# Feed-forward gates moved ahead of the token mixing, and the first attention operands and two engines taken out of the first phase barrier

### What is the reference?

```python
xn = _layernorm(x)
# attention branch: 16 heads of dimension 16, rotary embedding on q and k, softmax(q k^T / 4) v, output projection
x_prev = concatenate([zeros, xn[:, :-1, :]], axis=1)
xr = mu_r * xn + (1 - mu_r) * x_prev
xk = mu_k * xn + (1 - mu_k) * x_prev
r = sigmoid(xr @ W_r.T)
out = r * (square(relu(xk @ W_k.T)) @ W_v.T)
x = x + attention + out          # b_out is part of attention
```

### Which lines change?

In the first phase ScalarE computes both gates directly after the square and the second split, ahead of the scaling for the next mixing; VectorE applies the gates and adds to `x_in` ahead of the next chunk's mixing. The first pair's key and query buffers now lie on SBUF areas that are dead before the phase ends; their rows of ones are set at the program's start, the keys are loaded at the first of the last four steps and the queries at the last one. TensorE and VectorE announce the end of the phase but no longer wait for the others; TensorE waits for its score banks one by one instead. The maxima's small buffers move above the first phase's memory. The two small weight products inside the prelude come two tiles later, and GpSimd sets both rows of ones of the second key buffer.

```diff
@@ -76,6 +76,8 @@
         sb = allocator(keep)
         w_qk = sb("w_qk", [P, DT, 2 * D])
         w_v = sb("w_v", [P, DT, D])
+        sb("keys_rest", [P, S - DT * 3 * D])
+        xn = [sb(f"xn{p}", [P, TT, D]) for p in range(2)]
         wf_r = sb("wf_r", [P, DT, D])
         wf_k = sb("wf_k", [P, DT, D])
         wf_v = sb("wf_v", [P, DT, D])
@@ -84,7 +86,6 @@
         cos_t = sb("cos_t", [P, S])
         sin_t = sb("sin_t", [P, S])
         x_in = [sb(f"x_in{c}", [P, TT, D]) for c in range(NC)]
-        xn = [sb(f"xn{p}", [P, TT, D]) for p in range(2)]
         xn_t = [sb(f"xn_t{p}", [P, DT, CH + 1]) for p in range(2)]
         x_mix = [sb(f"x_mix{p}", [P, 2, DT, CH]) for p in range(2)]
         mu_rest = sb("mu_rest", [P, 2, DT])
@@ -105,15 +106,10 @@
         attn = ExitStack()
         sb = allocator(attn)
         NSTK, NOUT, NP, NST, NMX = 2, 3, 4, 3, 4
-        q_stk = [sb(f"q_stk{j}", [P, S]) for j in range(NSTK)]
-        k_stk = [sb(f"k_stk{j}", [P, S]) for j in range(NSTK)]
+        k_stk, q_stk = zip(*[(sb(f"k_stk{j}", [P, S]), sb(f"q_stk{j}", [P, S])) for j in range(NSTK)])
         v_head = [sb(f"v_head{j}", [P, 2, KT, 2 * HD]) for j in range(NSTK)]
         probs = [sb(f"probs{n}", [P, S]) for n in range(NP)]
         o_rest = [sb(f"o_head{j}", [P, 512]) for j in range(1, NOUT)]
-        max_part = [sb(f"max_part{i}", [P, KT, 4]) for i in range(NOUT)]
-        neg_max = sb("neg_max", [P, KT])
-        neg_hl = sb("neg_hl", [P, 2, KT])
-        neg_t = [sb(f"neg_t{j}", [P, 32]) for j in range(NOUT)]
         FOLD = 64
         mx_copy = [sb(f"mx_copy{i}", [P, 512]) for i in range(4)]
         mx_half = sb("mx_half", [P, 256])
@@ -181,6 +177,11 @@
         v_bias = sb("v_bias", [P, IT])
         row_bc = sb("row_bc", [P, 4, D])
         head_sel = sb("head_sel", [P, 32])
+        assert words[first] + words[keep] <= words[early]
+        max_part = [sb(f"max_part{i}", [P, KT, 4]) for i in range(NOUT)]
+        neg_max = sb("neg_max", [P, KT])
+        neg_hl = sb("neg_hl", [P, 2, KT])
+        neg_t = [sb(f"neg_t{j}", [P, 32]) for j in range(NOUT)]
         early.close()
         early_whole = ExitStack()
         sb = allocator(early_whole)
@@ -204,7 +205,7 @@
         parts_stored = sems("parts_stored", 4)
         kact_ready, gate_ready = sem("kact_ready"), sem("gate_ready")
 
-        ones_set, ones_set_too = sem("ones_set"), sem("ones_set_too")
+        ones_set = sem("ones_set")
         stk_loaded, neg_loaded = sems("stk_loaded", NSTK), sems("neg_loaded", NOUT)
         neg_stored = sems("neg_stored", NOUT)
         st_full, st_free = sems("st_full", NST), sems("st_free", NST)
@@ -332,9 +333,13 @@
 
             return segment != "tail" or c < NC
 
+        def leave_phase(eng):
+
+            eng.drain().then_inc(phase_done, 1)
+
         def end_phase(eng, n):
 
-            eng.drain().then_inc(phase_done, 1)
+            leave_phase(eng)
             eng.wait_ge(phase_done, 5 * n)
 
 
@@ -440,6 +445,14 @@
             load(0, 2)
 
             def step(segment, turn, c):
+                if segment == "tail" and c == 0:
+                    for j in range(4):
+                        sp.wait_ge(parts_stored[j], 16 * NC + OPEN_DMA)
+                    sp.wait_ge(ones_set, 1)
+                    load_keys(0, 0)
+                if segment == "tail" and c == NC - 1:
+                    Banks(sp, ring1, "tail", TURNS).arrived(("t", NC - 1, 1))
+                    load_queries(0, 0)
                 if there(segment, c + 3):
 
                     sp.wait_ge(x_stored[(c + 3) % NC], turn * 16 + (16 * (c > 0) + OPEN_DMA))
@@ -449,11 +462,6 @@
                     sp.wait_ge(lo_ready, turn * (4 * NC) + (4 * c + j + 1 + OPEN))
                     rows = dst[:, bass.ds(turn * D + tile * P, P), c * CH:(c + 1) * CH]
                     sp.dma_start(rows.rearrange("a p t -> p a t"), parts[j][:, :, :]).then_inc(parts_stored[j], 16)
-                if segment == "tail" and c == NC - 1:
-                    sp.wait_ge(gate_ready, B * NC)
-                    for j in range(4):
-                        sp.wait_ge(parts_stored[j], 16 * NC + OPEN_DMA)
-                    load_queries(0, 0)
                 sp.wait_ge(x1_ready, turn * NC + (c + 1))
                 dst = scratch_x[bass.ds(turn * S + c * CH, CH), :]
                 sp.dma_start(dst.rearrange("(t p) d -> p t d", p=P), x_in[c][:, :, :]).then_inc(x_stored[c], 16)
@@ -473,8 +481,6 @@
                             .then_inc(stk_loaded[j], 16)
 
             run_dense(sp, SEG1, step)
-            sp.wait_ge(ones_set, 1)
-            load_keys(0, 0)
             for c in range(NC):
                 sp.wait_ge(x_stored[c], 16 * B + OPEN_DMA)
             for j in range(4):
@@ -495,7 +501,6 @@
                         .then_inc(neg_loaded[i], 16)
 
             sp.wait_ge(ones_set, 2)
-            sp.wait_ge(ones_set_too, 1)
             load_queries(1, 1)
             load_keys(1, 1)
 
@@ -710,11 +715,14 @@
                     by_token(banks, ("fv", c, pair), pair, k_act, wf_v, DT)
 
             run_dense(pe, SEG1, step)
-            end_phase(pe, 1)
-
-
-            for bank in range(NRING):
+            leave_phase(pe)
+
+
+            def bank_empty(bank):
                 pe.wait_ge(free[bank], ring1.used[bank] + OPEN)
+
+            for bank in range(NST, NST + NMX):
+                bank_empty(bank)
 
             def max_scores(turn, u, tile, c):
 
@@ -778,8 +786,8 @@
             for tile in range(KT + AHEAD):
                 for c in range(4):
                     max_scores(0, tile // KT, tile % KT, c)
-                if tile in (KT - 4, KT - 2):
-                    merge_weights((tile - (KT - 4)) // 2)
+                if tile in (KT - 2, KT):
+                    merge_weights((tile - (KT - 2)) // 2)
             pe.wait_ge(w12_free, 2)
 
             def project_out(banks, turn, c):
@@ -820,7 +828,8 @@
                         first_projection()
 
             pe.wait_ge(ones_set, 3)
-            pe.wait_ge(ones_set_too, 1)
+            for bank in range(NST):
+                bank_empty(bank)
             run_units(pe, unit)
             xn_transposes2(Banks(pe, ring3, "head", 0), 0, 0)
             for third in range(3):
@@ -950,14 +959,14 @@
                 banks.was_read(("fk", c, 0))
                 banks.was_read(("fk", c, 1))
                 nc.scalar.activation(k_act[:, :, :], k_act[:, :, :], ACT.Square).then_inc(kact_ready, 1)
+                split_hi(1)
+                gate(0)
+                gate(1)
+                act.drain().then_inc(gate_ready, 1)
                 if there(segment, c + 1):
                     scale_before(turn, c + 1)
-                split_hi(1)
                 split_hi(2)
-                gate(0)
-                gate(1)
                 split_hi(3)
-                act.drain().then_inc(gate_ready, 1)
 
             run_dense(act, SEG1, step)
             end_phase(act, 1)
@@ -1196,7 +1205,6 @@
                     norm(turn, c + 2)
                 if there(segment, c + 1):
                     low_x(banks, turn, c + 1)
-                    mix(banks, turn, c + 1)
 
                 dve.wait_ge(gate_ready, turn * NC + (c + 1))
                 dve.wait_ge(bias_added, turn * NC + (c + 1))
@@ -1209,11 +1217,11 @@
                     dst = x_in[c][:, 2 * pair:2 * pair + 2, :].rearrange("p t d -> p (t d)")
                     v.scalar_tensor_tensor(dst, banks.arrived(item), 0.5, dst, ALU.mult, ALU.add).then_inc(banks.free(item), 1)
                 dve.drain().then_inc(x1_ready, 1)
+                if there(segment, c + 1):
+                    mix(banks, turn, c + 1)
 
             run_dense(dve, SEG1, step)
-            end_phase(dve, 1)
-
-            v.memset(k_stk[1][96:128, :], 1.0).then_inc(ones_set_too, 1)
+            leave_phase(dve)
 
 
             def maxima(turn, g_off, tile, c):
@@ -1447,6 +1455,10 @@
             for n, (lo, whole, hi) in enumerate(((w_qk_lo, w_qk, w_qk_hi), (w_v_lo, w_v, w_v_hi))):
                 pool.wait_ge(w1_hi, n + 1)
                 g_.tensor_tensor(lo[:, :, :].bitcast(F32R), whole[:, :, :], hi[:, :, :], ALU.subtract).then_inc(w1_lo, 1)
+            pool.drain()
+            for row in (32, 96):
+                g_.memset(k_stk[0][row:row + 32, :], 1.0)
+            pool.drain().then_inc(ones_set, 1)
             pool.wait_ge(tables_in, 3 * 16)
 
             def step(segment, turn, c):
@@ -1477,14 +1489,11 @@
                 low(3)
 
             run_dense(pool, SEG1, step)
-            pool.drain()
+            end_phase(pool, 1)
+
+
             for row in (32, 96):
-                g_.memset(k_stk[0][row:row + 32, :], 1.0)
-            pool.drain().then_inc(ones_set, 1)
-            end_phase(pool, 1)
-
-
-            g_.memset(k_stk[1][32:64, :], 1.0)
+                g_.memset(k_stk[1][row:row + 32, :], 1.0)
             pool.drain().then_inc(ones_set, 1)
             for j in range(NSTK):
                 g_.memset(v_head[j][:, :, :, HD:], 1.0)
```

### Where does the old version spend its time?

How to read it: one execution, slowest core, us unless ns; L and a number is a source line. 1 busy time by engine, 2 the same in 40 slices (tenths; PEclk the granted TensorE clock), 3 DMA queues, 4 the chain that set the end, 5 groups by cost and what they waited for, 6 DMA issues and landing times.

```text
span 3511.4 us, 87949 instructions
## 1 busy us (share of the span) xinstructions
PE 3378.7 (96%) x29392; PEld 1815.0 (52%) x29392; DVE 3121.2 (89%) x6136; ACT 2773.2 (79%) x5222; POOL 1612.0 (46%) x2619
## 2 busy tenths in 40 slices
PE   7999799999999999999999999999999998999995
PEld 5777444444444444444444444444444446878885
DVE  7887699999899999999998999999999965878785
ACT  4555199999899998999998999989999995555553
POOL 6888344444344444344443444444444431555544
PEclk9999699999999999999999999999999999999998
DMA  4554411111112111111121111112111121112110
GB/s 152 148 152 137 108 23 25 24 24 25 24 24 37 30 23 25 24 25 24 32 35 25 24 24 25 24 25 37 30 24 24 25 63 38 51 50 72 55 55 24
DMA packets 92187, 159.53 MB, mean 45 GB/s; under 512 B 18624, under 2 KB 54944, under 8 KB 85344
## 3 DMA queue, kind: packets, MB, share of 16 engines
q1 hardware_dynamic: 91744, 153.86, 19.8%
HBM read 93.01 MB, written 60.82 MB: 44 GB/s over the span
## 4 chain that ended last, share of the span: by engine, by line
PE 73%; issue 7%; POOL 5%; DVE 5%; POOLq 3%; ACT 2%; DVEq 2%; DMA 1%; SPq 0%; ACTq 0%
PE psum L749 31%; PE psum L727 21%; PE psum L736 19%; POOLq L1459 3%; POOL r_cos L1460 2%; PE psum L655 1%; POOL r_sin L1458 1%; POOL x_in L1468 1%; POOL parts L1464 1%; DVE psum L1360 1%; DVE stats L1301 1%; ACT xn L1001 1%; ACT z L1001 1%; DVEq L1299 1%; ACT aw_wide L1087 0%
## 5 line engine op out<-in xcount | busy, mean ns | idle before, releaser
L1223 DVE TENSOR_REDUCE max_part<-psum 128x1 f32<-128x512 f32 x3846 | 2350.5, 678 | 91.6 <-PE psum L727 74.6
L972 ACT ACTIVATE probs<-psum 128x512 f32<-128x512 f32 x4096 | 2159.4, 604 | 216.6 <-PE psum L736 208.5
L727 PE MATMUL psum<-k_stk,q_stk 48*128 48x512 f32 x4096 | 1474.5, 455 | 31.2 <-DMA k_stk<-scratch_k 17.6
L736 PE MATMUL psum<-q_stk,k_stk 50*128 50x512 f32 x4096 | 1459.7, 451 | 2.3 <-ACT probs L972 2.3
L749 PE MATMUL psum<-probs,v_head 128*32 128x340 f32 (+3 forms) x16384 | 1210.2, 390 | 0.1
L1495 POOL TENSOR_TENSOR mx_half<-mx_copy 128x256 f32<-128x256 f32 x750 | 378.7, 505 | 1186.2 <-ACT mx_copy L882 1111.6
L727 PEld LDWEIGHTS psum<-k_stk,q_stk 48*128 48x128 f32 x4096 | 658.7, 188 | 498.1 <-issue 444.2
L736 PEld LDWEIGHTS psum<-q_stk,k_stk 50*128 50x128 f32 x4096 | 655.9, 186 | 455.9 <-ACT probs L972 435.5
L749 PEld LDWEIGHTS psum<-probs,v_head 128*32 128x32 f32 x16384 | 378.0, 109 | 489.1 <-issue 465.3
L1499 POOL TENSOR_TENSOR mx_copy<-mx_half,mx_copy 128x256 f32<-128x256 f32 x500 | 297.7, 595 | 73.5 <-issue 0.2
L1497 POOL TENSOR_SCALAR mx_half<-mx_half 128x256 f32<-128x256 f32 x750 | 233.2, 311 | 120.7 <-issue 120.7
(11 more groups left out here) (173 smaller groups left out, 3765.8 us busy)
## 6 DMA issues: line engine op xcount, KB each, us to landing
q_stk<-scratch_q SPq DMA_DIRECT2D x192, 128.0 KB, 4.3
k_stk<-scratch_k SPq DMA_DIRECT2D x192, 128.0 KB, 7.4
scratch_q<-parts SPq DMA_DIRECT2D x32, 512.0 KB, 3.6
scratch_k<-parts SPq DMA_DIRECT2D x32, 512.0 KB, 4.4
scratch_o<-o_head SPq DMA_DIRECT2D x256, 34.0 KB
x_in<-in_x SPq DMA_DIRECT2D x16, 512.0 KB, 3.8
scratch_x<-x_in SPq DMA_DIRECT2D x16, 512.0 KB, 4.5
a_raw<-scratch_o SPq DMA_DIRECT2D x32, 256.0 KB
```

Source lines behind the costliest of these rows:

```text
L727: mm(psum[:, NST + n % NMX, :], q_stk[buffer(u)][rows, q0:q0 + P].bitcast(F32R), k_stk[buffer(u)][rows, k0:k0 + 512].bitcast(F32R), start= ...
L736: mm(psum[:, n % NST, :], k_stk[buffer(j)][rows, kt * P:(kt + 1) * P].bitcast(F32R), q_stk[buffer(j)][rows, q0:q0 + 512].bitcast(F32R), st ...
L972: nc.scalar.activation(probs[kt % NP][:, c * 512:(c + 1) * 512], psum[:, n % NST, :], ACT.Exp, scale=HD ** -0.5).then_inc(st_free[n % NST], 1)
L1223: v.tensor_reduce(max_part[g_off % 3][:, row, chunk:chunk + 1], psum[:, NST + n % NMX, :], AX.X, ALU.max)\
```

### How fast was the old version?

| | |
|---|---|
| median of 3 runs | 3516.2 us (3509.39 to 3516.36) |
| profiled execution, its own time | 3513.2 us |
| its span | 3511.4 us |
| mean granted TensorE clock | 0.977 |
| TensorE matmul (PE) busy | 3378.7 us, 96% |
| VectorE (DVE) busy | 3121.2 us, 89% |
| ScalarE (ACT) busy | 2773.2 us, 79% |
| GpSimd (POOL) busy | 1612.0 us, 46% |

### What was expected?

TensorE was taken to pace the first phase and VectorE's reductions the prelude. 21 us (first phase) + 15.5 (boundary) - 1.5 (weight wait, memsets and key loads) = 35 us of 3516, or about 3480 us, range 3469 to 3492 us.

### Did it help?

The edit saved 1.1% of the run time.

The changed kernel takes 3476.86 us (median of 4 runs, 3472.9 to 3483.08) against 3516.14 us (median of 4 runs, 3509.39 to 3516.36). The ratio is 0.9894, 95% interval 0.9881 to 0.9907: 1.1% faster, 39 us by the medians and 36.4 us by the two profiled spans (3511.4 and 3475.0 us). The forecast was 3480 us with a range of 3469 to 3492 us.

The account below looks back on a forecast made before the run.

Parts of the forecast that it names:

- TensorE's wait for the bank: First phase, 15 of 16 steps: with the gates first, the bank is free before TensorE asks for it; 21 us.
- two reasons for the late bank: First phase: VectorE reaches the bank only after the next mixing (2.73 us) and after ScalarE's gates, behind splits awaiting GpSimd.
- the danger that the prediction gave to the other side: First phase: late mixing delays rotation and GpSimd's chain, 2.7 us in each of 16 steps, about 3544 us; chance slower 0.03.
- its 40.6 us of waiting for ScalarE's split: First phase: GpSimd, almost as full as TensorE, loses most of this wait, so that it can follow.
- The boundary: First phase's end: early operands and no barrier let VectorE go on at once, last sum about 1 us earlier; 15.5 us.
- The step that was mis-sized: Prelude: weights behind the barrier gain perhaps 6 us; 1 us off for a wait at products standing two tiles later.

### Why was the prediction right?

**The main cause.** The kernel became faster because TensorE no longer stops once in every step of the first phase for a PSUM bank that VectorE frees late, and because attention's maxima no longer stand still at the phase's end until their operands are loaded. Up to attention's first exponential this brought 34.8 us, of 36.4 us between the two profiled executions and 39 us between the medians: the first phase's last sum ends 22.9 us earlier (362.8 to 339.9 us), the gap from there to the first maximum fell from 14.6 to 0.2 us, and the prelude became 2.5 us longer (57.2 to 59.6 us): 22.9 + 14.4 - 2.5 = 34.8 us. From there to the end the profiles differ by 1.6 us, less than kernels differ among themselves in which that stage is the same (3067.4 to 3077.6 us). The last 3 us between the medians are within the spread of the runs (3509 to 3516 us before, 3473 to 3483 us after).

**TensorE's wait for the bank.** The prediction said that the early gates free the bank before TensorE asks for it, and counted 21 us for the phase; this step held. It is 22.9 us: steps of 19.72 us instead of 21.17 us (14 x 1.45 = 20.3 us) and 3.1 us in the first step, less about half a microsecond at the last. Three other kernels with this first phase reach its last sum 0.2 to 1.2 us later, so 21.7 to 22.9 us is what the traces bear. TensorE's 18.8 us of waiting for VectorE's sum are gone, and it was busy for 302.5 of 303 us (285.3 us before). With both orders put back and the boundary left new, the kernel took 3502.2 us and its step was 21.17 us again, with 17.8 us of that wait in 14 steps, where the kernel before has 17.7 us.

**That it needs both engines.** The prediction named ScalarE's gates behind the splits and VectorE's mixing ahead of the sum as two reasons for the late bank. With ScalarE's order alone new the step was 20.84 us and the time 3494.1 us; with VectorE's alone new the step was 24.19 us and the time 3546.8 us, slower than before the change. The two reasons do not add up; one stands behind the other. In the kernel before, VectorE was through with the four mixing instructions (2.73 us for all four together) and then stood 2.6 us a step for ScalarE's signal (39.1 us in 15 steps), so the signal came last. With ScalarE's order alone new the signal is early and the mixing is what comes last: VectorE stood 33.1 us there for the scaling, which is now behind the gates. With VectorE's order alone new, the mixing is behind a signal that itself waits for GpSimd's last rotation: VectorE stood 5.38 us for it in one step, and TensorE waited 25.8 us in 12 steps for banks that the late rotation frees. So the danger that the prediction gave to the other side, about 2.7 us a step for a late rotation, is real: this variant lost 3.0 us a step against before. It does not arise in the change as made. There TensorE waited for a rotation only twice, 0.5 us in all, which bears out that nothing of it is asked for before TensorE is through its queries and keys. The prediction also let GpSimd lose most of its 40.6 us of waiting for ScalarE's split: that wait fell to 9.1 us, while the wait for the rotation grew from 13.3 to 20.1 us.

**The boundary.** The prediction took 15.5 us for the start of the maxima, from the gap and a last sum about 1 us earlier. The gap gave 14.4 us. The earlier sum did not come: with the boundary alone changed the last sum ends at 362.8 us, as before. The prediction did not say whether the early loads or the missing barrier pays. With the barrier put back for TensorE and VectorE but the operands loaded early, the kernel took 3482.2 us, and the first exponential came 6.9 us later than after the change (6.3 us counted from the last sum); with no barrier but the operands loaded late it took 3489.9 us, the first exponential came 16.0 us later, and TensorE stood 19.34 us for the keys. No run has the new orders with the whole old boundary; as an estimate from the stages, its first exponential would come at about 340 + 14.6 + 57.2 = 412 us. Against that the early loads alone (406.7 us) bring about 5 us and the missing barrier alone (415.8 us) nothing, while both together (399.8 us) bring 12 us. The early loads are the condition for the rest, and they need free buffers before the phase ends.

**The step that was mis-sized.** The prediction let the second block's weights, which come behind the barrier, gain perhaps 6 us where the maxima gain 15.5, and took 1 us off for a wait in the prelude. Counted, like the maxima's gain, from the first phase's end, they gained 1.8 us: they arrive 36.0 us behind the last sum (375.9 us) against 37.8 us before (400.6 us). The last to arrive at the barrier is SyncE, which waits there for its last stores, the last of them issued at 341.8 us. Waits of the kernel after, 325 to 440 us:

```profile
POOL k_stk L1496 <- SPq L338: 5.8, 1, 5.8
```

GpSimd's memset behind the barrier comes at 347.1 us, 7.2 us behind the last sum, where it was 10.2 us before. That is 3 us gained, but GpSimd then sets two blocks of ones instead of one (3.63 against 1.80 us) ahead of the loads. So the prelude lost 2.5 us, where the prediction took off 1 us for the wait and 0.5 us for memsets and key loads. With the products two tiles earlier, TensorE stood 5.01 instead of 1.30 us for the weights and the prelude grew by another 2.6 us, so the move hides a part of this wait.

**The sum.** 21 + 15.5 - 1.5 = 35 us forecast, 34.8 us found up to the first exponential. That agreement is partly luck: the phase gave 1.9 us more, the boundary 1.1 us less, and the prelude took 1.0 us more than the 1.5 us that were taken off, and these misses cancel.

### What carries over to other kernels?

Where an engine waits for a buffer that another frees late, follow the freeing instruction back through every engine's program order. Here two orders had to change together; one alone brought less than a quarter of the step's gain (0.33 of 1.45 us), the other alone made the step 3.0 us longer. At a barrier between phases, ask first which operand of the next phase arrives last: without the barrier but with late loads TensorE still stood 19.3 us, and only with early loads did leaving out the barrier bring its 6 us. A load that stays behind the barrier becomes the next limit as soon as the phase in front of it starts early.

### What did the runs show of the hardware?

TensorE's granted clock fell at the start of the prelude although the engine had no long stop. Windows of the kernel after (window, length, PE, PEld, DVE, ACT and POOL busy us, granted clock, DMA share, GB/s):

```profile
340.00:342.00 2.00, 0.98 (x2) 0.37 (x2) 1.86 (x4) 0.00 (x0) 1.36 (x2) 1.00 0.51 186
342.00:344.00 2.00, 1.83 (x4) 0.88 (x4) 2.00 (x5) 0.00 (x0) 0.00 (x0) 0.61 1.11 280
344.00:346.00 2.00, 2.00 (x5) 1.01 (x4) 2.00 (x4) 0.00 (x0) 0.00 (x0) 0.50 1.03 290
...
405.00:410.00 5.00, 5.00 (x34) 2.02 (x36) 3.38 (x6) 3.34 (x7) 0.00 (x0) 0.50 0.01 2
410.00:415.00 5.00, 5.00 (x50) 2.00 (x48) 4.26 (x7) 3.96 (x8) 3.65 (x9) 0.93 0.02 5
```

It is at full speed (2.4 GHz) until 342 us and at half (1.2 GHz) from 344 us, and TensorE's longest pause ahead of the fall was 1.87 us (339.0 to 340.9 us). It returns at about 411 us, behind the first exponentials; between 380 and 390 us, around the two products, it was up for a while (0.84 and 0.82). Before the change the same fall came within a stop of 17.6 us. It is thus not the stop that keeps the prelude at half clock: from the first maximum until the clock is back for good, TensorE spent 60 us at half clock before the change and 61 us after it. The Trainium skill ("TensorE: Matmul & The Clock Gate", Part 1) says that the gate follows how busy the array has been; the trace agrees in so far as the clock goes down where matmuls come at the pace of VectorE's reductions, 17 in 10.25 us or 0.60 us each. The half clock did not set that pace: the first four reductions, ahead of the fall, began 0.60 us apart (340.14, 340.75, 341.34 and 341.94 us), as did those behind it, when VectorE was busy for 2.00 of 2.00 us.
